# Rebuilding the setup of a two-stage adaptive-normalisation FFN kernel: load queues, first product, weight rounding, decoder order

**Trace summary.** The page is one execution under the profiler, slowest core; times in us unless marked ns, Lnnn a source line. Parts: engine busy times, 40 slices in busy tenths (PEclk is TensorE's granted clock), DMA queues, the critical chain, the costliest instruction groups (busy, mean ns, idle before and its releaser), DMA issues. The chain is left out here.

```text
span 448.4 us, 6383 instructions
## 1 busy us (share of the span) xinstructions
PE 380.6 (85%) x1978; PEld 318.9 (71%) x1978; DVE 325.7 (73%) x614; ACT 294.4 (66%) x410; POOL 151.2 (34%) x160
## 2 busy tenths in 40 slices
PE   2546986896787999899989998999899969988996
PEld 1445875664766888688868886888688748777785
DVE  1967699767985898589858986797689768764352
ACT  1423761667289957995799579957995798674520
POOL 2341690035002822382238123811371146040011
PEclk9967998969558999899989998999899989996899
DMA  7971000660000000300030002000000100010011
GB/s 230 416 300 49 0 0 1 218 205 0 1 0 2 1 1 1 95 1 1 1 94 0 0 0 94 0 0 15 34 0 1 35 12 3 1 47 0 2 47 47
DMA packets 13416, 21.92 MB, mean 49 GB/s; under 512 B 1744, under 2 KB 10576, under 8 KB 12752
## 3 DMA queue, kind: packets, MB, share of 16 engines
q1 hardware_dynamic: 13392, 21.62, 13.8%
HBM read 17.42 MB, written 4.19 MB: 48 GB/s over the span
## 5 line engine op out<-in xcount | busy, mean ns | idle before, releaser
L1249 PE MATMUL pbank<-wst,gelu 128*128 128x258 f32 x512 | 129.1, 389 | 0.4
L1249 PEld LDWEIGHTS pbank<-wst,gelu 128*128 128x128 f32 x512 | 94.7, 192 | 13.4 <-issue 0.5
L793 DVE SCALAR_TENSOR_TENSOR cv<-hbank,convw_s,cv 128x504 f32<-128x504 f32 x64 | 47.4, 742 | 58.5 <-ACT cv L475 58.4
L482 ACT ACTIVATE hid<-cv 128x512 f32<-128x512 f32 x64 | 75.1, 1173 | 3.5 <-DVE cv L801 3.3
L400 POOL TENSOR_TENSOR rstd<-ln_stat,minus_half 128x1 f32<-128x1 f32 x32 | 23.1, 723 | 134.9 <-DVE ln_stat L892 134.9
L1145 PE MATMUL hbank<-xq_hi,w1q 128*128 128x512 f32 x128 | 47.7, 457 | 19.3 <-DVE cv L801 18.1
L475 ACT ACTIVATE cv<-hbank,convb_s,convw_s 128x512 f32<-128x512 f32 x64 | 49.1, 771 | 12.7 <-PE hbank L1145 12.6
L414 POOL TENSOR_TENSOR square_sum<-square_sum,square 128x512 f32<-128x512 f32 x36 | 46.1, 1281 | 30.1 <-ACT square L506 29.8
L1104 PE MATMUL gbank<-modw_s,xm 128*128 128x256 f32 x128 | 42.1, 466 | 5.9 <-DVE y L743 5.9
L801 DVE SCALAR_TENSOR_TENSOR cv<-hbank,convw_s,cv 128x504 f32<-128x504 f32 x64 | 46.9, 733 | 0.0
L499 ACT ACTIVATE gelu<-hbank 128x512 f32<-128x512 f32 x64 | 35.4, 601 | 15.2 <-PE hbank L1238 15.2
(11 more groups left out here) (138 smaller groups left out, 609.5 us busy)
## 6 DMA issues: line engine op xcount, KB each, us to landing
xt_in<-in_x_t SPq DMA_DIRECT2D x8, 512.0 KB, 5.2
xs<-in_x SPq DMA_DIRECT2D x8, 512.0 KB, 7.6
xs<-in_dec_w SPq DMA_DIRECT2D x1, 3840.0 KB, 15.8
out<-xs SPq DMA_DIRECT2D x7, 512.0 KB, 3.0
hid<-in_w_t SPq DMA_DIRECT2D x2, 1024.0 KB, 8.3
gelu<-in_fc_t SPq DMA_DIRECT2D x1, 1024.0 KB, 19.1
gelu<-in_proj_t SPq DMA_DIRECT2D x1, 1024.0 KB, 21.2
modw_s<-in_mod_w SPq DMA_DIRECT2D x1, 256.0 KB, 2.8
```

Of the source, the lines that this page charges most:

```text
L482: nc.scalar.activation(hid[:, :, c], cv[:, c % 4, :], ACT.Silu).then_inc(silu_done, 1)
L793: nc.vector.scalar_tensor_tensor(out=o[:, :, 1:SEQ], in0=h[:, :, 0:SEQ - 1], scalar=convw_s[:, c, 0:1], in1=o[:, :, 1:SEQ], op0=ALU.mult, ...
L1249: nc.tensor.matmul(pj[:, 0:C + 2], gelu[:, p, c, t * P:(t + 1) * P], wst[:, c, :], start=(c == 0), stop=(c == HC - 1))
```

**Old kernel.**

- median of 3 runs: 449.34 us (446.75 to 449.73)
- the profiled execution's own time, and its span: 450.59 us, 448.4 us
- busy share of the span: PE, DVE, ACT, POOL: 85%, 73%, 66%, 34%
- 0 to 41.3 us: busy PE, DVE, ACT, POOL: 18.63, 26.70, 10.92, 14.39 us
- 210 to 260 us (loop): busy PE, DVE, ACT: 46.75, 39.97, 39.77 us
- granted TensorE clock, 110 to 160 us and 160 to 210 us: 0.73 and 0.97 of full speed
- three DVE passes that make w1 ternary (L686, L688, L690): 2.92, 2.79, 2.79 us, from 18.73 to 27.30 us
- demodulation of group 0, first half (L743): at 27.22 us
- ACT's weight sum of one weight (L462): 1.91 us
- vector add that takes one decoder unit out of PSUM (L700): 0.85 to 1.11 us

**Task.**

```python
# layer 0: modulated product, demodulated per batch, then a ternary-weight FFN with a conv
styles = cond @ (affine_w * gain).T + affine_b                   # [64, 256]
ws     = weight[None] * styles[:, None]
y      = einsum('blc,oc->blo', x * styles[:, None], weight) * rsqrt(sum(ws * ws, 2) + 1e-8)[:, None]
y      = clip(y + bias, -256, 256)
scale  = 1 / clip(mean(abs(w)), 1e-5); wq = clip(round(w * scale), -1, 1) / scale      # w1 and w2
h      = einsum(act_quant(y), wq1)          # act_quant: int8 per token
h      = silu(depthwise_conv1d(h, conv_w, conv_b))              # 3 taps along the tokens
x      = x + einsum(act_quant(h), wq2)
# layer 1: weights decoded per batch (rank 30), ternary FFN with a layernorm
U      = (cond @ W_dec + b_dec).reshape(64, 257, 30)
z      = x @ (U @ V)[:, :-1] + (U @ V)[:, -1:]
h      = layernorm(gelu(z @ absmean(W_fc).T), ln_w, ln_b)       # absmean: ternary weights
out    = x + h @ absmean(W_proj).T
```

**Change tried.**

- The setup's loads are issued on two queues: SP's as before, and ACT's, which takes `mod_w`, the first `x_t` and `w1`. On SP's queue `x_t` of group 1 and `fc` now stand ahead of the decoder's weights.
- Group 0's modulated product goes into four banks, one per 128 tokens, in one piece; its demodulation product has banks of its own.
- `w1` and `w2` are rounded by ACT into int8 and clipped by one DVE pass each; `w1`'s pass comes after group 0's quantisation, `w2`'s (formerly three POOL passes) after the low part of group 0's quantised rows.
- Decoder units 0 and 1 move from step -1 to step 0, where four units now follow hidden chunks 4 to 7. The sums of `w2`, `fc` and `proj` come later; POOL makes `fc` ternary before `proj`; `proj_sums` moves behind group 1's transposes.

```diff
@@ sync, scalar: loads
+            sp.dma_start(stylew_s, style_w).then_inc(ld_style, 16)
             for h in range(2):
                 sp.dma_start(cond_s[:, h * BATCHES:(h + 1) * BATCHES], cond_t).then_inc(ld_style, 16)
-            sp.dma_start(modw_s[:, :, :], mod_w).then_inc(ld_mod, 16)
-            sp.dma_start(xt_in[:, 0, :, :], x_t[:, :, 0:GT]).then_inc(ld_xt[0], 16)
-            sp.dma_start(raw["w1"], w1_t.rearrange("p a b -> p (a b)")).then_inc(ld_w["w1"], 16)
...
+            act.dma_start(modw_s[:, :, :], mod_w).then_inc(ld_mod, 16)
+            act.dma_start(xt_in[:, 0, :, :], x_t[:, :, 0:GT]).then_inc(ld_xt[0], 16)
+            act.dma_start(raw["w1"], w1_t.rearrange("p a b -> p (a b)")).then_inc(ld_w["w1"], 16)
@@ gpsimd
                 if isinstance(j, int) and s == 0:
+                    ternary_raw(2, "fc", fc_quant)
                     scaled_proj()
-                    ternary(2, "fc", raw["fc"], fc_quant)
...
             modulate((0, 0))
-            ternary(1, "w2", w2q[:, :, :].rearrange("p a b -> p (a b)"), w2_quant)
@@ scalar
+            def round_weight(n, name):
+
+                act.wait_ge(wscale_step, 4 * n + 3)
+                nc.scalar.activation(w_int[:, n % 2, :], raw[name], ACT.Copy, scale=wstat[:, n, 2:3])\
+                  .then_inc(w_rounded, 1)
...
                 if setup == 0:
-                    act.wait_ge(w1_quant, 3)
-                    act.wait_ge(w2_quant, 3)
+                    round_weight(1, "w2")
                 for c in range(HC):
                     if b is not None:
                         centre_tap(num(b), c)
+                    if setup == 0 and c == 2:
+                        weight_sum(3, "proj")
...
                 if setup == -1:
+                    round_weight(0, "w1")
+                    weight_sum(1, "w2")
                     weight_sum(2, "fc")
@@ vector
-            def ternary_w1():
...
+            def ternary(n, to, done):
+
+                dve.wait_ge(w_rounded, n + 1)
+                nc.vector.tensor_scalar(to.rearrange("p a b -> p (a b)"), w_int[:, n, :], 1.0, -1.0, ALU.min, ALU.max)\
+                  .then_inc(done, 1)
...
                     if setup == 0 and c == 0:
+                        weight_scale(2)
+                    if setup == 0 and c == 3:
                         weight_scale(3)
-                    if setup == 0 and c in (4, 6):
-                        decoder_unit(c // 2)
+                    if setup == 0 and c >= 4:
+                        decoder_unit(c - 4)
...
                 if setup == -1:
-                    decoder_unit(0)
-                    decoder_unit(1)
+                    ternary(0, w1q[:, :, :], w1_quant)
...
                 if setup == -1:
-                    weight_scale(2)
+                    weight_scale(1)
+                    ternary(1, w2q[:, :, :], w2_quant)
@@ tensor
+            def first_modulated():
+
+                pe.wait_ge(xm_ready, CK)
+                for t in range(TT):
+                    for k in range(CK):
+                        nc.tensor.matmul(first_bank(t)[:, 0:C],
+                                         xm[:, k, t * P:(t + 1) * P], modw_s[:, k, :], start=(k == 0), stop=False)
+                pe.wait_ge(sel_ready, 1)
+                pe.wait_ge(demod_split, 1)
+                for t in range(TT):
+                    mm = nc.tensor.matmul((hbank[1] if t >= 2 else gbank[0])[:, t % 2 * C:(t % 2 + 1) * C],
+                                          sel[:, t * P:(t + 1) * P], demod_parts[:, :], start=True, stop=True)
+                    if t % 2:
+                        mm.then_inc(demod_psum, 1)
+                pe.wait_ge(bias_split, 1)
+                for t in range(TT):
+                    mm = nc.tensor.matmul(first_bank(t)[:, 0:C],
+                                          sel[:, t * P:(t + 1) * P], bias_parts[:, :], start=False, stop=True)
+                    if t % 2:
+                        mm.then_inc(y_psum, 1)
...
                     if setup == 0 and c == 0:
+                        weight_total(2)
+                    if setup == 0 and c == 4:
                         weight_total(3)
-                    if setup == 0 and c in (3, 5):
-                        decoder_unit(c // 2 + 1)
-                    if c in (2, 4) and a is not None:
+                    if setup == 0 and c >= 4:
+                        decoder_unit(c - 4)
+                    if setup == -1 and c == 2:
+                        first_modulated()
+                    if c in (2, 4) and a is not None and setup != -1:
                         modulated(a, c // 2 - 1)
...
                     decoder_unit(4)
                     decoder_unit(5)
-                    proj_sums()
                 if setup == -1:
-                    decoder_unit(0)
-                    decoder_unit(1)
+                    weight_total(1)
...
                     transpose_xq(a)
-                if setup == -1:
-                    weight_total(2)
                 if setup == 0:
+                    proj_sums()
                     offset_product()
```

More of the change, by code:

```diff
@@ L142, in adaln_ffn_program @@
         rstd = sb("rstd", [P, TT])
+        w_int = hq[:, 4:8, :].rearrange("p a b -> p (a b)").bitcast(INT8).rearrange("p (s n) -> p s n", s=2)
         raw = {
@@ L158, in adaln_ffn_program @@
         ld_mod = sem("ld_mod")
+        ld_bias = sem("ld_bias")
         ld_w = {n: sem("ld_" + n) for n in raw}
@@ L176, in adaln_ffn_program @@
         wscale_step = sem("wscale_step")
+        w_rounded = sem("w_rounded")
+        demod_split = sem("demod_split")
+        bias_split = sem("bias_split")
         w1_quant = sem("w1_quant")
@@ L241, in unit_bank, with first_bank @@
             return pbank[unit % 2] if unit < 4 else hbank[unit - 4]
+        def first_bank(t):
+            return (gbank[1], hbank[0], hbank[2], hbank[3])[t]
         def total_bank(n):
-            return pbank[n] if n < 2 else hbank[n]
+            return pbank[n % 2]
         def num(g):
@@ L279, in _ @@
         def _(sp):
+            sp.dma_start(stylew_s, style_w).then_inc(ld_style, 16)
             for h in range(2):
                 sp.dma_start(cond_s[:, h * BATCHES:(h + 1) * BATCHES], cond_t).then_inc(ld_style, 16)
-            sp.dma_start(stylew_s, style_w).then_inc(ld_style, 16)
             sp.dma_start(styleb_s[:, :], style_b).then_inc(ld_style, 16)
-            sp.dma_start(modw_s[:, :, :], mod_w).then_inc(ld_mod, 16)
-            sp.dma_start(bias_s[:, :], mod_bias.to_broadcast([P, C])).then_inc(ld_mod, 16)
-            sp.dma_start(xt_in[:, 0, :, :], x_t[:, :, 0:GT]).then_inc(ld_xt[0], 16)
-            sp.dma_start(raw["w1"], w1_t.rearrange("p a b -> p (a b)")).then_inc(ld_w["w1"], 16)
+            sp.dma_start(bias_s[:, :], mod_bias.to_broadcast([P, C])).then_inc(ld_bias, 16)
             sp.dma_start(raw["w2"], w2_t.rearrange("p a b -> p (a b)")).then_inc(ld_w["w2"], 16)
@@ L290, in _ @@
             sp.dma_start(convb_s[:, :], conv_b).then_inc(ld_conv, 16)
+            sp.dma_start(xt_in[:, 1, :, :], x_t[:, :, GT:2 * GT]).then_inc(ld_xt[1], 16)
+            sp.dma_start(raw["fc"], fc_t.rearrange("p a b -> p (a b)")).then_inc(ld_w["fc"], 16)
             sp.dma_start(decw_s, dec_w).then_inc(ld_dec, 16)
@@ L294, in _ @@
             sp.dma_start(declb_s, dec_last_b.to_broadcast([P, P])).then_inc(ld_dec, 16)
-            sp.dma_start(raw["fc"], fc_t.rearrange("p a b -> p (a b)")).then_inc(ld_w["fc"], 16)
             sp.dma_start(raw["proj"], proj_t.rearrange("p a b -> p (a b)")).then_inc(ld_w["proj"], 16)
-            sp.dma_start(xt_in[:, 1, :, :], x_t[:, :, GT:2 * GT]).then_inc(ld_xt[1], 16)
             sp.dma_start(v_s, v_t).then_inc(ld_ln, 16)
@@ L362, in modulate @@
                         ALU.mult).then_inc(xm_ready, 1)
-                pool.wait_ge(setup_dve, 5)
+                pool.wait_ge(consts_ready, 8)
                 nc.gpsimd.tensor_copy(
@@ L367, in modulate, with ternary_raw @@
                   .then_inc(sel_ready, 1)
-            def ternary(n, name, to, done):
+            def ternary_raw(n, name, done):
                 w = raw[name]
@@ L376, in ternary @@
                 pool.wait_ge(done, 2)
-                nc.gpsimd.tensor_scalar(to, w, 1.0, -1.0, ALU.min, ALU.max).then_inc(done, 1)
+                nc.gpsimd.tensor_scalar(w, w, 1.0, -1.0, ALU.min, ALU.max).then_inc(done, 1)
             def scaled_proj():
                 w = raw["proj"]
-                ternary(3, "proj", w, proj_quant)
+                ternary_raw(3, "proj", proj_quant)
                 pool.wait_ge(proj_quant, 3)
@@ L489, in take_demod @@
                 if isinstance(n, int) and n == 0:
-                    act.wait_ge(setup_dve, 12)
-                nc.scalar.activation(demod_b[:, u, :], gbank[0][:, :], ACT.Copy).then_inc(demod_ready, 1)
+                    act.wait_ge(bias_split, 1)
+                src = hbank[1] if isinstance(n, int) and n == 0 and u == 1 else gbank[0]
```

(63 more changed lines are left out.)

**After the run.** The kernel needs nearly the same time, 0.36% more.

The changed kernel takes 450.32 us (median of 20 runs, 448.80 to 451.52) against 448.80 us for the kernel before, run beside it (20 runs, 446.75 to 450.91): a ratio of 1.0036, with an interval of 1.0022 to 1.0050. It is a third of a per cent slower. The profiled execution of the kernel after happens to be a short one of its kind (449.5 us, span 447.3), that of before a long one (450.59 us), so the traces are compared mark by mark and not by their ends.

The account below looks back on a forecast made before the run. The first 80 us, a dependent chain with no engine full, were taken to set the gain: first tap 9.5 us earlier, less about 2.5 in step 0 and 3 at proj_sums, put at about 4.5 us; 444.8 us, range 439 to 449.

Parts of the forecast that it names:

- That the first 80 us are a serial chain, and that a lead in it reaches the end: First 80 us: dependent steps with no engine full; whatever they gain should pass through the untouched rest.
- That the demodulation tables come about 1 us earlier, so that the second half of group 0's product is demodulated near 21 us: Setup, group 0: tables about 1 us earlier, four products at once, second half done near 21 us, 12 us earlier.
- That the product, the demodulation and w1's pass no longer wait for each other: Setup: nothing of w1's passes stands ahead of demodulation; one w1 clip of about 2.5 us, hidden product near 30 us.
- That step 0 gives back about 2.5 us for two more decoder units, a weight sum and scales: Step 0: these additions cost about 2.5 us, so the clip of group 1 comes 7 us earlier.
- That proj_sums behind the transposes delays the transposes of the maxima by about 3 us: Step 0: proj_sums, 3.67 us, leaves PE's wait for quantisation; transposes of the maxima about 3 us later relative to the rest.
- The sum: Whole kernel: first tap some 9.5 us earlier, less the later losses, leaves about 4.5 us.
- The way to the other side: Decoder units starve the convolution, proj_sums stalls, longer lower clock follows: 452 us; slower by over 1% was given 0.07.

**Why the prediction was wrong.**

Forecast was 444.8 us, 1% faster; measured were 450.32 us, 0.36% slower than the kernel before.

The main cause of the measured outcome is that two things in the change, each worth about 0.85%, cancel what its rebuilt start gains. First, the loads on ACT's queue, which made the 1 KB style bias, with which the chain begins, land at 9.4 us in place of 4.1: with these three loads put back into the one queue of before, in their old order, and all else as changed, the kernel took 446.63 us, 0.9951 of the kernel before. Second, the place of `proj_sums` (4.11 us of PE), behind group 1's transposes, where DVE then waits 4.01 us for PE: with it alone put back ahead of them the kernel took 446.57 us, 0.9952. With both put back it took 442.0 us, 0.9854, 6.5 us less than the kernel before beside it. What is left of the change is then a gain of 1.5%; with these two parts in it, it stands at 1.0036.

The prediction's steps, one by one:

- **That the first 80 us are a serial chain, and that a lead in it reaches the end.** Right in the main. With the three loads back in one queue group 0's clip began 5.25 us earlier than in the changed kernel, and the time was 3.8 us lower: most of the lead arrived, not all.
- **That the demodulation tables come about 1 us earlier, so that the second half of group 0's product is demodulated near 21 us.** This step failed. It took the durations of the old trace and treated the second queue as free. The high half of the tables (the 64-row subtraction) came at 21.35 us in place of 16.38; with one queue it came at 14.71, so without the second queue the step would have held. The style bias, 1 KB, landed at 9.4 us in place of 4.1: 1.5 MB of `x_t` and `w1` had been issued ahead of it on the other queue, and its 128 packets of 8 bytes were spread among w1's packets of 8 KB, to 8.9 us. The second half was demodulated by 27.75 us. In the first 5 us the loads moved 196 GB/s against 104 before, so more was in flight early; it was the wrong bytes. The Trainium skill (DMA: Bandwidth & Descriptors, "Issuing engines are not separate DMA queues") says that loads of all issuing engines run on the same 16 DMA engines, and that a second issuer only saves time in issuing. By that rule the second queue could bring the first bytes under way sooner, but no more bandwidth once the engines are full, and the trace agrees: from 10 to 15 us 410 GB/s were moved with two queues, and 410 with one.
- **That the product, the demodulation and w1's pass no longer wait for each other.** Right, and the pass is shorter than sized: DVE's pass over w1 takes 1.22 us, where 2.5 were put down and three passes took 8.5 before. With one queue the second half is demodulated by 22.50 us, against 32.91 before, 10.4 us earlier; forecast were 12.
- **That step 0 gives back about 2.5 us for two more decoder units, a weight sum and scales.** Too small: from the first tap to group 1's clip it took 22.03 us, 18.39 before, so 3.6. With two of the units moved ahead of group 0's transposes that stretch was 19.8 us, so about 2.2 us go with them; the rest was not taken apart. That place is no cure: there the units took 7.07 us at a granted clock of 0.50 and held up the transposes, and the kernel took 453.32 us.
- **That proj_sums behind the transposes delays the transposes of the maxima by about 3 us.** Right in mechanism and size. From group 1's clip to these transposes it took 15.75 us, 3.1 us more than before, and 3.3 us more than with `proj_sums` put back; the time moved by 3.8 us.
- **The sum.** Of 9.5 us forecast at the first tap there were 4.0, and all of that and more was spent by 78 us. With the three loads back in one queue the first tap came at 35.15 us, 9.3 us earlier than before, so the loads are 5.3 of the 5.5 us that were missing there. Step 0 then took 1.1 us more than put down. The terms as written, 9.5 - 2.5 - 3, make 4.0 us and not the 4.5 that the forecast took off.
- **The way to the other side: units that starve the convolution, a stall by proj_sums and a longer stretch at the lower clock, for 452 us.** The first two came in part: 3.6 us in step 0, and a wait of 4.01 us of DVE for PE at the maxima. The third did not show: the granted clock from 110 to 160 us was 0.80, against 0.73 before. The loads were not in this rival.

Not settled: in the two traces the delay of 2.7 us at the maxima has shrunk to 0.2 us at group 2's clip, while the medians differ by 1.5 us. The granted clock is 0.98 from 88.5 to 110 us after, 0.84 before, so the stretches at the lower of the two clocks (1.2 and 2.4 GHz) fell elsewhere; how much of the delay that hides on average, two traces don't tell.

**What to carry to other kernels.**

In an opening that the loads fill, put the loads in the order in which the chain needs them, smallest and first-needed first, and count what a second queue puts beside the small ones: 1.5 MB issued up to 0.9 us earlier on another queue held a 1 KB load for 5 us. Before moving work to make room, look what its engine does at both places: `proj_sums` cost nothing in a 6 us wait, and most of its 4 us one wait later. And when an edit frees the first wait, check which load ends the next one: with ACT's two large loads held until the style loads had landed, the first matmul began at 4.68 us, but `w1` landed 17.0 us after its issue and group 0's clip came 6.1 us later than in the changed kernel.

**What the runs showed of the hardware that was not expected.**

- **Two queues shared the DMA engines by packets, not by bytes.** In the kernel after, from 3 to 9 us, SP's queue started 494 packets of more than 4 bytes and ACT's 458, but with 0.19 MB against 1.72 MB. The 1 KB style bias, 128 packets of 8 bytes, so took about as long as the 128 packets of 8 KB of `w1` beside it. The Trainium skill (DMA: Bandwidth & Descriptors, "Queues, rings and completion order") says that each DMA engine takes turns between the queues, a packet at a time. The trace agrees: a queue apart from the large load gained the small one little, since it was cut into as many packets. With the two large loads held until the style loads had landed, `w1` shared in the same way, with `fc` in packets of 8 KB and then the decoder's weights in packets of 30 KB, and took 17.0 us to land against 7.4. Turns do not explain one thing there: the first packet of `x_t` started at 8.82 us, over 4 us after its issue at 4.66, when `w2` was nearly through; the cause is open.
- **What made w1's pass short is not shown.** 2048 elements per partition from int8 to the rounded float32 type took DVE 1.22 us, with POOL idle; the last of the three passes from float32 took 2.79 us before, beside POOL's passes over `w2` (18.60 to 26.22 us). In the kernel after, the clip of 1024 float32 elements took 0.68 us in the loop and 2.25 us at 62.44 us, beside POOL's multiply of group 2's rows (61.54 to 63.58 us). So POOL may be the cause as well as the type, and no run separates them.
- **PE's lower clock about doubles small setup work.** 32 decoder matmuls of 64 columns took 7.07 us at a granted clock of 0.50 after an idle of 4.29 us, and 3.68 us at 1.00.
